# A block kernel with attention, a shared unit and routed experts: the second choice's rows of all eight batches added by their loading DMA, the first batch loaded in halves, and half of a shared unit moved ahead of the last product

## The chip, the cores and the metric

The kernel runs on one core of one Trainium2 chip. The metric is the device time of one execution in microseconds; a run's time is compared as the median of several executions.

## What is computed

The input `x` has 8 batches of 512 tokens with 128 features. After a layer norm `xn`, two branches are added to `x`:

```python
xn = layernorm(x)
# attention branch: q, k, v = MLP(xn) each (Linear 128x128, GELU, Linear 128x128)
scores = (q @ k.T) / sqrt(128 * 256) * tril(ones)      # no softmax
attn   = layernorm(scores @ v) * ln_w + ln_b
# feed-forward branch
a, g   = split(xn @ Ws1 + bs1)                          # shared unit, 256 wide
ys     = (a * gelu(g)) @ Ws2 + bs2
logits = (xn @ Wr + br) / 1.5                           # 12 experts
w      = softmax(top_2(logits))                         # two choices for each token
yr     = sum over the two choices of w_k * expert_k(xn) # expert: GEGLU, 384 wide
return x + attn + ys + yr
```

## The kernel before

All five engines run lists that are written out by hand, with semaphores between them. A tile is 128 tokens, a batch is four tiles, and `x_all` holds all 32 tiles in SBUF: it is the input at first and becomes the sum of everything at the end, when the stores read it.

**Head.** SP loads `x` in groups of batches (`load_x`, L300); the first two groups have one batch each. VectorE takes the statistics of each tile (`a_stats`, L648), GpSimd (POOL) takes the root (`a_root`, L395), VectorE and ScalarE normalize (`a_normal`), TensorE (PE) transposes (`transposes`, L1172), and ScalarE writes the transposed tiles twice, once as the high part `xT_hi`; VectorE writes the rest, `xT_lo` (`a_low`, L709). PE meanwhile runs 80 small matmuls on zeros, the loop `WARM` (L1169), ahead of its first transposes.

**Items.** 24 items, three for each batch (q, k, v), go through `hidden(m)` (three matmuls into bank 0 or 1), a GELU on ScalarE (`gelu`, L463, into `h_sb`) and `second(m)` (L1223). For v, the product `second` is written at L1235 and read by VectorE in `values` (L722). The router's logits, its two choices for each token and the places in the experts' regions are computed beside them, and POOL scatters each token's row twice into DRAM (`push`, L400). The ranks of the last group (`ranks(4)`) come just ahead of `second(23)`.

**Shared unit.** `shared_up(b, c)` is six matmuls of 512 columns in split precision (three for the gate, three for the other half), `shared_gate` (L519) the GELU on ScalarE, `shared_product(b, c)` (L883) the product on VectorE into `shared_act`, `shared_down(b)` (L1289) eight matmuls, which the profile shows as 16 records, and `add_shared(b)` (L906) the sum into `x_all`. The units of batches 0 to 2 follow the items, that of batch 3 and half of 4 surround the experts, and the rest is the tail. Then comes attention.

**Experts.** 43 tiles of 256 slots. The rows of a tile are loaded from DRAM (L343), go through the expert's matrices, and POOL scatters them, 128 at a time, to `result` in DRAM (`scatter_rows`, L412). The region of `result` for choice 0 and that for choice 1 each have a row for every token. Some of the 43 tiles hold no token; SP waits only for those that do (L365 to L368) and then loads results, while POOL still issues the scatters of the empty ones.

**Tail.** For batches 2, 3 and 0 (`LOADS`), one plain load on SP (L370) brings both choices, 512 KB, and VectorE adds them one after the other (`add_choice`, L1114). For batches 4, 1, 5, 6 and 7 (`ADDING_LOADS`), SP loads choice 0 (L372, 256 KB), and when it has landed POOL issues a load of choice 1 that adds into the same tile (L440, 256 KB); VectorE then adds the sum in one instruction (`add_both`, L1126). POOL's list has these five behind all its scatters. SP stores a batch when the counter `x_add` has reached its number in `SUMMED` (L375), and batch 7 in halves (`HALF_SUMMED`, L378). `DOWN_FREE` holds the numbers at which a bank of `shared_down` is free again. VectorE's list in the tail (L1131 to L1153) mixes these adds with the shared products, and each instruction waits for the one ahead of it in the list. `add_last(n)` (L1119) adds half n of batch 7's shared result.

Of the kernel before, what the change touches and what calls it, by code (L numbers as in the profile page):

```python
# [20 lines left out]
P = 128  # L21
BATCH, SEQ, D = 8, 512, 128
TOKENS = BATCH * SEQ
TPB = SEQ // P
# [56 lines left out]
EARLIER = AHEAD + 2 * BATCH  # L81
SUMMED = {2: EARLIER + 2, 3: EARLIER + 5, 0: EARLIER + 7, 4: EARLIER + 8, 1: EARLIER + 10, 5: EARLIER + 11, 6: EARLIER + 13}
HALF_SUMMED = (EARLIER + 15, EARLIER + 16)

DOWN_FREE = {6: EARLIER + 4, 7: EARLIER + 9}


LOADS = (2, 3, 0)
ADDING_LOADS = (4, 1, 5, 6, 7)
STORES = (2, 3, 0, 4, 1, 5, 6)  # L90
# [35 lines left out]
def block_kernel(nc, x, first_consts, route_consts, last_consts, bias_cols, bias_rows, w1, w2, ws1, ws2, expert1, expert2,  # L126
# [15 lines left out]
    with ctx:  # L142
# [3 lines left out]
        def sem(name):  # L146
            return ctx.enter_context(nc.semaphore(name))

        def sems(*names):
# [71 lines left out]
            "first_in", "route_in", "last_in", "cols_in", "rows_in", "w1_in", "w2_in", "shared_in")  # L221
        x_in = [sem(f"x_in{g}") for g in range(len(GROUPS))]
        a_two = [sem(f"a_two{g}") for g in range(len(GROUPS))]
        set_up, numbered, cast, w1_high, w1_low, ws1_high, ws1_low, q_bias, ln_bias = sems(
# [22 lines left out]
        def batch(ap, b):  # L247
            return ap[:, b * TPB:(b + 1) * TPB, :]

        def half(ap, n):  # L250
            return ap[:, n * TPB // 2:(n + 1) * TPB // 2, :]

# [46 lines left out]
        def _(sp):  # L299
            def load_x(g):  # L300
                sp.dma_start(x_all[:, tiles_of(g), :], x_tiled[:, tiles_of(g), :]).then_inc(x_in[g], 16)

            load_x(0)
            sp.dma_start(cst1[:, :], first_consts).then_inc(first_in, 16)
# [62 lines left out]
            for u in range(ROW_RING):  # L367
                sp.wait_ge(e_s[u], counts[ROW_RING - 1 - u])  # L368
            for b in LOADS:
                sp.dma_start(y_in_sb[b], result_tiled[:, :, b * TPB:(b + 1) * TPB, :]).then_inc(y_in[b], 16)  # L370
            for b in ADDING_LOADS:
# [71 lines left out]
        @block.scalar  # L443
        def _(act):
            act.wait_ge(set_up, 5)
            nc.scalar.activation(table_in[:, :], half_neg[:, 0:1], ACT.Gelu)
# [166 lines left out]
        def _(dve):  # L613
# [34 lines left out]
            def a_stats(g):  # L648
                at = tiles_of(g)
                dve.wait_ge(x_in[g], 16)  # L650
                for t in range(at.start, at.stop):
                    last = nc.vector.bn_stats(stats[:, t, :], x_all[:, t, :])
                last.then_inc(a_stat, 1)
# [459 lines left out]

            def add_choice(b, k):  # L1114
                dve.wait_ge(y_in[b], 16)
                dve.wait_ge(x_add, last_add[b])
                added(b, nc.vector.tensor_tensor(batch(x_all, b), batch(x_all, b), y_in_sb[b][:, k, :, :], ALU.add))

            def add_last(n):  # L1119
# [10 lines left out]

            add_choice(2, 0)  # L1131
            shared_product(4, 1)
            add_choice(2, 1)
            shared_product(5, 0)
            add_choice(3, 0)
            shared_product(5, 1)
            add_shared(4)
            add_choice(3, 1)
            add_choice(0, 0)
            shared_product(6, 0)  # L1140
            add_choice(0, 1)
            shared_product(6, 1)
            add_both(4)
            add_shared(5)
            add_both(1)
            shared_product(7, 0)
            add_both(5)
            shared_product(7, 1)
            add_shared(6)
# [6 lines left out]
        def _(pe):  # L1156
# [66 lines left out]
            def second(m):  # L1223
# [9 lines left out]
                else:  # L1233
                    for t in range(TPB):
                        last = mm(bank[2 + u][:, t * D:(t + 1) * D], h_sb[:, u, t * P:(t + 1) * P], w2_sb[:, n, :], start=True, stop=True)  # L1235
                    last.then_inc(b_o, 1)

            pe.wait_ge(first_in, 16)
            transposes(0)
# [9 lines left out]
            for m in range(ITEMS):  # L1249
# [5 lines left out]
                if m == 0:  # L1255
                    pe.wait_ge(cast, 1)
                    ranks(0)
                second(m)
                if m == 10:
# [9 lines left out]
                elif m == 22:  # L1269
                    ranks(4)  # L1270

            def shared_up(b, c):
                n = CS * b + c
                gate, to = shared_banks(b, c)
                at = slice(b * SEQ, (b + 1) * SEQ)
                if b and b != AHEAD - 1:
                    pe.wait_ge(d_gate, n - CS + 1)
                cols = slice(HS + c * P, HS + (c + 1) * P)
                split_mm(gate[:, :], ws1_hi[:, cols], ws1_lo[:, cols], xT_hi[:, at], xT_lo[:, at]).then_inc(d_g, 1)
                if b == AHEAD - 1:  # L1280
                    pe.wait_ge(c_out, BATCH - 2 + c)
                elif (b, c) == (AHEAD, 0):
                    pe.wait_ge(c_out, BATCH)
                elif b:
                    pe.wait_ge(d_act, n - CS + 1)
                cols = slice(c * P, (c + 1) * P)
                split_mm(to[:, :], ws1_hi[:, cols], ws1_lo[:, cols], xT_hi[:, at], xT_lo[:, at]).then_inc(d_a, 1)

# [53 lines left out]

            pe.wait_ge(ws1_low, 1)
            pe.wait_ge(a_hi, BATCH)
            for b in range(AHEAD - 1):
                for c in range(CS):
                    shared_up(b, c)
                if b:
                    shared_down(b - 1)
# [119 lines left out]
```

## Time and profile before

| | us |
|---|---|
| median of three runs | 291.29 |
| lowest, highest | 290.45, 291.59 |
| the profiled execution's own time | 291.03 |
| its span in the profile | 288.9 |
| PE busy | 281.6 |
| VectorE (DVE) busy | 234.7 |
| ScalarE (ACT) busy | 203.5 |
| GpSimd (POOL) busy | 165.6 |

The span is what the profiler sees between the first and the last instruction; the execution's own time has some 2 us around it. Busy time of matmuls is modelled and overlaps, so a busy PE may still wait for a moment between two stages. POOL's time is mostly the issuing of indirect DMAs.

### The profile page before, as it was taken

The numbers are of one execution on the slowest core, as the hardware profiler recorded it, in microseconds if no ns is written. First come the engines' busy times: TensorE is split into PE (matmuls) and PEld (weight loads), VectorE is DVE, ScalarE is ACT, GpSimd is POOL, SyncE is SP. The second block draws the span as 40 slices with busy tenths as digits, with TensorE's granted clock in tenths as the row PEclk, the third lists the DMA queues.
The fourth block names the chain that finished last, engine by engine and source line by source line (L and its number), as shares of the span: only waits on it lengthen the run. The fifth ranks groups of instructions, "written<-read, shape, count | busy, mean of one in ns | idle before, by whom it ended". The sixth has DMA issues, their size and how long they took to land.

```text
span 288.9 us, 7004 instructions
## 1 busy us (share of the span) xinstructions
PE 281.6 (97%) x2211; PEld 264.0 (91%) x2211; DVE 234.7 (81%) x704; ACT 203.5 (70%) x447; POOL 165.6 (57%) x171
## 2 busy tenths in 40 slices
PE   8999999999999999999999999999999999999994
PEld 8777777689999999999999999999999999999883
DVE  4999995775676849887989898888989898976694
ACT  3697788651223447899999999999998998886330
POOL 3357777777777503677655555555555555555830
PEclk9999999999999999999999999999999999999999
DMA  6925654115459340587787877788787887757898
GB/s 204 301 80 167 198 186 131 48 58 168 144 177 349 113 112 3 146 280 234 267 252 252 248 257 256 240 274 254 246 251 231 252 269 253 240 189 253 277 196 231
DMA packets 40628, 59.85 MB, mean 207 GB/s; under 512 B 5456, under 2 KB 24528, under 8 KB 40368
## 3 DMA queue, kind: packets, MB, share of 16 engines
q1 hardware_dynamic: 35072, 48.13, 54.7%
q0 software_dynamic: 5520, 11.28, 12.2%
q8 instruction: 17, 0.28, 0.4%
q14 instruction: 19, 0.16, 0.2%
HBM read 45.24 MB, written 15.17 MB: 209 GB/s over the span
## 4 chain that ended last, share of the span: by engine, by line
PE 91%; DVE 4%; ACT 1%; DMA 1%; issue 1%; POOL 0%; DVEq 0%; POOLq 0%
PE bank L1385 20%; PE bank L1160 13%; PE bank L1161 13%; PE bank L1162 13%; PE bank L1232 5%; PE bank L1304 4%; PE bank L1360 3%; PE bank L1338 3%; PE bank L1235 3%; PE bank L1315 2%; PE bank L1209 2%; PE bank L1188 2%; PE bank L1340 2%; PE bank L1210 2%; PE bank L1217 2%; PE bank L1329 2%
## 5 line engine op out<-in xcount | busy, mean ns | idle before, releaser
L415 POOL DMA_INDIRECT result<-h_sb,wide x86 | 85.7, 997 | 66.7 <-ACT h_sb L573 52.4
L1160 PE MATMUL bank<-parts_hi,xT_hi 128*128 128x256 f32 x258 | 83.0, 322 | 0.2 <-DVE parts_lo L1048 0.2
L1385 PE MATMUL bank<-down,wide 128*128 128x128 f32 x516 | 78.4, 275 | 0.0
L409 POOL DMA_INDIRECT slot_x<-wide,slot x64 | 62.7, 980 | 21.6 <-issue 19.2
L567 ACT ACTIVATE gate_sb<-bank,down 128x256 f32<-128x256 f32 x129 | 61.3, 475 | 19.2 <-PE bank L1162 18.1
L1162 PE MATMUL bank<-parts_hi,xT_lo 128*128 128x256 f32 x258 | 72.8, 282 | 0.0
L1161 PE MATMUL bank<-parts_lo,xT_hi 128*128 128x256 f32 x258 | 72.6, 281 | 0.0
L1385 PEld LDWEIGHTS bank<-down,wide 128*128 128x128 f32 x516 | 68.2, 191 | 0.3 <-DVE wide L1054 0.2
L1054 DVE SCALAR_TENSOR_TENSOR wide<-bank,down,gate_sb 128x256 f32<-128x256 f32 x129 | 61.5, 477 | 3.5 <-ACT gate_sb L567 1.8
L1160 PEld LDWEIGHTS bank<-parts_hi,xT_hi 128*128 128x128 f32 x258 | 49.2, 191 | 0.6 <-DVE parts_lo L1048 0.6
L1161 PEld LDWEIGHTS bank<-parts_lo,xT_hi 128*128 128x128 f32 x258 | 49.1, 190 | 0.0
L1162 PEld LDWEIGHTS bank<-parts_hi,xT_lo 128*128 128x128 f32 x258 | 48.7, 189 | 0.0
L1043 DVE TENSOR_TENSOR xT_lo<-up,xT_hi 128x768 fp32r<-128x768 f32 x43 | 41.0, 953 | 0.0
L554 ACT ACTIVATE xT_hi<-up 128x768 fp32r<-128x768 f32 x43 | 36.0, 837 | 0.0
L1062 DVE TENSOR_TENSOR h_sb<-bank,down 128x256 f32<-128x256 f32 x43 | 18.3, 425 | 16.8 <-PE bank L1385 16.7
L573 ACT ACTIVATE h_sb<-h_sb,wide 128x128 f32<-128x128 f32 x86 | 29.7, 400 | 1.6 <-DVE h_sb L1062 1.6
L524 ACT ACTIVATE gate_sb<-bank,bcol 128x512 f32<-128x512 f32 x16 | 11.0, 689 | 15.6 <-PE bank L1162 15.6
L468 ACT ACTIVATE h_sb<-bank,bcol 128x512 f32<-128x512 f32 x24 | 16.5, 687 | 6.8 <-PE bank L1232 6.4
L1048 DVE TENSOR_TENSOR parts_lo<-bank,parts_hi 128x256 fp32r<-128x256 f32 x43 | 17.8, 413 | 2.4 <-ACT parts_hi L558 2.4
L558 ACT ACTIVATE parts_hi<-bank 128x256 fp32r<-128x256 f32 x43 | 16.2, 377 | 1.4 <-PE bank L1360 1.4
L1360 PE MATMUL bank<-cst,wide 128*128 128x128 f32 x86 | 16.4, 272 | 0.0
L1232 PE MATMUL bank<-h_sb,w_sb 128*128 128x512 f32 x32 | 16.3, 597 | 0.0
(134 smaller groups left out, 482.1 us busy)
## 6 DMA issues: line engine op xcount, KB each, us to landing
up<-in_expert SPq DMA_DIRECT2D x43, 384.0 KB, 3.4
down<-in_expert SPq DMA_DIRECT2D x43, 259.0 KB, 4.1
wide<-slot_x SPq DMA_DIRECT2D x43, 132.0 KB, 3.2
out<-x_all SPq DMA_DIRECT2D x7, 256.0 KB, 5.5
slot_x<-in_pads SPq DMA_DIRECT2D x12, 132.0 KB
x_all<-in_x SPq DMA_DIRECT2D x3, 512.0 KB, 6.1
wide<-wide SPq DMA_DIRECT2D x3, 512.0 KB, 3.9
kT_all<-result SPq DMA_DIRECT2D x3, 512.0 KB, 5.1
```

Of the source, the lines that this page charges most:

```text
L409: nc.gpsimd.indirect_dma_start(slot_x, bass.IndirectOffsetOnAxis(ap=slot[:, k, t:t + 1], axis=0), wide[k][:, t, :], None).then_inc(pushed[ ...
L415: nc.gpsimd.indirect_dma_start(result, bass.IndirectOffsetOnAxis(ap=xs_sb[j % ROW_RING][:, s, D:D + 1].bitcast(u32), axis=0), ys_sb[:, j % ...
L554: nc.scalar.activation(e1_hi[j % 2], e1_sb[k][:, :], ACT.Copy).then_inc(e_whi, 1)
L567: nc.scalar.activation(egate[:, m % 4, :], bank[UP_BANKS[m % 4]][:, 0:SLOTS], ACT.Gelu, bias=e2_sb[j % WEIGHT_RING][:, CR + c:CR + c + 1]) ...
L573: nc.scalar.activation(ys_sb[:, j % RESULT_RING, n, :], ys_sb[:, j % RESULT_RING, n, :], ACT.Copy, scale=xs_sb[j % ROW_RING][:, n, D + 1:D ...
L1043: nc.vector.tensor_tensor(e1_lo[j % 2], e1_sb[j % WEIGHT_RING][:, :], e1_hi[j % 2].bitcast(fp32), ALU.subtract).then_inc(e_lo, 1)
L1054: nc.vector.scalar_tensor_tensor(eact[:, j % 2, c, :], bank[UP_BANKS[m % 4]][:, SLOTS:2 * SLOTS], e2_sb[j % WEIGHT_RING][:, c:c + 1], egat ...
L1160: mm(dst, w_high, x_high, start=True, stop=False)
L1161: mm(dst, w_high, x_low, start=False, stop=False)
L1162: return mm(dst, w_low, x_high, start=False, stop=True)
L1232: mm(bank[2 + u][:, :], w2_sb[:, n, :], h_sb[:, u, :], start=True, stop=True).then_inc(b_o, 1)
L1385: last = mm(bank[u][:, s * D:(s + 1) * D], eact[:, u, c, s * P:(s + 1) * P], e2_sb[j % WEIGHT_RING][:, W_DOWN + c * D:W_DOWN + (c + 1) * D ...
```

## The change

It has three parts.

1. `LOADS` is gone, and `ADDING_LOADS` holds all eight batches, in the order 2, 3, 0, 4, 1, 5, 6, 7. SP loads only choice 0 of each, POOL issues eight adding loads in place of five, and VectorE has one add for each batch (`add_both`). VectorE's list of the tail is written anew, and the numbers of `SUMMED`, `HALF_SUMMED` and `DOWN_FREE` follow it.
2. The first batch of `x` is loaded in two halves of two tiles: the first on SP, the second on ScalarE's queue, ahead of everything else there. VectorE waits for the second ahead of its third tile.
3. `shared_up(0, 0)`, both halves of the six matmuls, is moved from behind the items to a place ahead of `second(23)`, behind `ranks(4)`'s position in the list.

```diff
-SUMMED = {2: EARLIER + 2, 3: EARLIER + 5, 0: EARLIER + 7, 4: EARLIER + 8, 1: EARLIER + 10, 5: EARLIER + 11, 6: EARLIER + 13}
+SUMMED = {2: EARLIER + 2, 3: EARLIER + 3, 0: EARLIER + 4, 4: EARLIER + 6, 1: EARLIER + 7, 5: EARLIER + 8, 6: EARLIER + 10}
...
-LOADS = (2, 3, 0)
-ADDING_LOADS = (4, 1, 5, 6, 7)
+ADDING_LOADS = (2, 3, 0, 4, 1, 5, 6, 7)
...
-            load_x(0)
+            sp.dma_start(half(x_all, 0, TPB), half(x_tiled, 0, TPB)).then_inc(x_in[0], 16)
...
-            for b in LOADS:
-                sp.dma_start(y_in_sb[b], result_tiled[:, :, b * TPB:(b + 1) * TPB, :]).then_inc(y_in[b], 16)
...
+            nc.scalar.dma_start(half(x_all, 1, TPB), half(x_tiled, 1, TPB)).then_inc(x_half, 16)
             act.wait_ge(set_up, 5)
...
                 for t in range(at.start, at.stop):
+                    if t == TPB // 2:
+                        dve.wait_ge(x_half, 16)
                     last = nc.vector.bn_stats(stats[:, t, :], x_all[:, t, :])
...
+                if m == ITEMS - 1:
+                    pe.wait_ge(ws1_low, 1)
+                    pe.wait_ge(a_hi, BATCH)
+                    shared_up(0, 0)
                 second(m)
...
             for b in range(AHEAD - 1):
                 for c in range(CS):
-                    shared_up(b, c)
+                    if b or c:
+                        shared_up(b, c)
```

VectorE at the end of its list, before: `L1117` is `add_choice`, `L889` a shared product, `L909` `add_shared`, `L1129` `add_both`, `L1124` a half of `add_last`.

```order
L1117 TENSOR_TENSOR x_all<-x_all,kT_all 128x512 x2
L889 SCALAR_TENSOR_TENSOR shared_act<-bank,bcol,gate_sb 128x512
L1117 TENSOR_TENSOR x_all<-x_all,kT_all 128x512
L889 SCALAR_TENSOR_TENSOR shared_act<-bank,bcol,gate_sb 128x512
L1129 TENSOR_TENSOR x_all<-x_all,v_all 128x512
L909 TENSOR_TENSOR x_all<-x_all,bank 128x512
L1129 TENSOR_TENSOR x_all<-x_all,kT_all 128x512
L889 SCALAR_TENSOR_TENSOR shared_act<-bank,bcol,gate_sb 128x512
L1129 TENSOR_TENSOR x_all<-x_all,v_all 128x512
L889 SCALAR_TENSOR_TENSOR shared_act<-bank,bcol,gate_sb 128x512
```

The same engine and place now, from batch 6's first product to batch 7's second; `L1124` is now `add_both`.

```order
L889 SCALAR_TENSOR_TENSOR shared_act<-bank,bcol,gate_sb 128x512
L1124 TENSOR_TENSOR x_all<-x_all,kT_all 128x512
L889 SCALAR_TENSOR_TENSOR shared_act<-bank,bcol,gate_sb 128x512
L1124 TENSOR_TENSOR x_all<-x_all,kT_all 128x512 x2
L909 TENSOR_TENSOR x_all<-x_all,bank 128x512
L1124 TENSOR_TENSOR x_all<-x_all,v_all 128x512
L889 SCALAR_TENSOR_TENSOR shared_act<-bank,bcol,gate_sb 128x512
L1124 TENSOR_TENSOR x_all<-x_all,kT_all 128x512
L889 SCALAR_TENSOR_TENSOR shared_act<-bank,bcol,gate_sb 128x512
```

Every add that now stands between two products is one of an accumulating load: the first product of batch 7 has four of them ahead of it, where it had those of batches 4 and 1, and the second has five, where it had three.

POOL at the end of its list, before (`L415` the scatters, `L440` the accumulating loads):

```order
L415 DMA result<-h_sb,wide 14080x128 x80
L440 DMA v_all<-result 128x512
L440 DMA kT_all<-result 128x512
L440 DMA v_all<-result 128x512 x3
L142 UNCONDITIONAL_BRANCH
```

and now (`L412` and `L437`):

```order
L412 DMA result<-h_sb,wide 14080x128 x80
L437 DMA kT_all<-result 128x512 x3
L437 DMA v_all<-result 128x512
L437 DMA kT_all<-result 128x512
L437 DMA v_all<-result 128x512 x3
L140 UNCONDITIONAL_BRANCH
```

The three loads of batches 2, 3 and 0 are new and stand ahead of the five.

PE around `second(23)` now: `L1224` is `second` of items 21 and 22, `L1188` to `L1191` the ranks, `L1152` to `L1154` the shared unit's matmuls, `L1227` `second(23)`.

```order
L1224 MATMUL bank<-h_sb,w_sb 128x512 x2
L1188 MATMUL bank<-marks,before 128x96
L1189 MATMUL bank<-cum,ones 128x96
L1191 MATMUL bank<-cum,ones 128x12
L1152 MATMUL bank<-xT_hi,ws_hi 128x512
L1153 MATMUL bank<-xT_lo,ws_hi 128x512
L1154 MATMUL bank<-xT_hi,ws_lo 128x512
L1152 MATMUL bank<-xT_hi,ws_hi 128x512
L1153 MATMUL bank<-xT_lo,ws_hi 128x512
L1154 MATMUL bank<-xT_hi,ws_lo 128x512
L1227 MATMUL bank<-w_sb,h_sb 128x128 x4
```

Before, the product of item 23 stood directly behind the ranks, and the six matmuls behind it.

## Rows read from the trace of the kernel before

**Rows 1.** The page: the span, and each engine's busy us, share and instructions.
```profile
span 288.9 us, 7004 instructions
...
PE 281.6 (97%) x2211; PEld 264.0 (91%) x2211; DVE 234.7 (81%) x704; ACT 203.5 (70%) x447; POOL 165.6 (57%) x171
```
**Rows 2.** Waits of PE over the span: us in total, times, longest.
```profile
PE bank L1235 <- ACT h_sb L468: 0.4, 1, 0.4
```
**Rows 3.** Timeline of the tail: start us, us, engine, line, operation, tiles, count.
```profile
271.06 13.63 SPq L375 DMA_DIRECT2D out<-x_all  x7
...
272.24 1.00 POOL L440 DMA_DIRECT2D v_all<-result  x1
...
280.82 3.73 PE L1304 MATMUL bank<-ws_sb,shared_act 128*128 128x128 f32 x32
281.28 0.75 DVE L889 SCALAR_TENSOR_TENSOR shared_act<-bank,bcol,gate_sb 128x512 f32<-128x512 f32 x1
282.81 0.69 DVE L909 TENSOR_TENSOR x_all<-x_all,bank 128x512 f32<-128x512 f32 x1 [0.78 <-PE bank L1304]
283.60 1.29 DVE L1129 TENSOR_TENSOR x_all<-x_all,v_all 128x512 f32<-128x512 f32 x2
284.99 0.95 DVE L1124 TENSOR_TENSOR x_all<-x_all,bank 128x256 f32<-128x256 f32 x2
```
**Rows 4.** The accumulating loads' line, `L440`: durations in ns, and us from issue to landing.
```profile
L440 POOL DMA_DIRECT2D v_all<-result x4: 1004/1783/2303, 272.2 to 274.6; - x4
...
DMA to landing us min/median/max: 4.5/7.2/9.3
```
**Rows 5.** The same line, 272.2 to 272.8 us: the first accumulating load alone.
```profile
DMA to landing us min/median/max: 4.5/4.5/4.5
```
**Rows 6.** Windows of 2 us: window, length, busy per engine, PEclk, DMA share, GB/s.
```profile
269.00:271.00 2.00, 2.00 (x10) 1.63 (x10) 1.31 (x3) 1.28 (x3) 1.66 (x2) 1.00 1.01 378
275.00:277.00 2.00, 2.00 (x14) 1.77 (x13) 2.00 (x5) 0.84 (x2) 1.86 (x3) 1.00 0.99 161
...
283.00:285.00 2.00, 1.56 (x14) 1.36 (x13) 1.79 (x4) 0.00 (x0) 0.00 (x0) 1.00 1.13 338
```
**Rows 7.** DMA queues, 275 to 277 us: packets, MB, share of 16 engines.
```profile
q0 software_dynamic: 175, 0.32, 99.4%
```
**Rows 8.** DMA queues, 275 to 283 us.
```profile
q0 software_dynamic: 647, 1.17, 84.0%
q1 hardware_dynamic: 1092, 0.55, 24.2%
```
**Rows 9.** The chain that ended last, its first piece: start us, us, what.
```profile
0.73 2.81 DMA x_all<-in_x
```
**Rows 10.** Windows again, in the head.
```profile
2.60:3.00 0.40, 0.40 (x7) 0.40 (x5) 0.00 (x0) 0.00 (x0) 0.00 (x0) 1.00 1.08 324
```
**Rows 11.** Timeline of the head, 1 to 11 us.
```profile
1.36 6.46 PEld L1166 LDWEIGHTS bank<-zeros 128*128 128x128 f16 x80 [1.36 <-issue]
...
3.64 0.87 DVE L652 BATCH_NORM_STATS2 stats<-x_all 128x6 f32<-128x128 f32 x4 [3.64 <-DMA x_all<-in_x]
...
7.82 0.42 PEld L1178 LDWEIGHTS bank<-cst,wide 128*128 128x128 f32 x4
...
9.01 0.59 ACT L461 ACTIVATE xT_hi<-bank 128x512 fp32r<-128x512 f32 x1
...
10.02 0.68 DVE L712 TENSOR_TENSOR xT_lo<-s_all,xT_hi 128x512 fp32r<-128x512 f32 x1
```
**Rows 12.** Timeline around item 23, 58 to 61 us.
```profile
58.14 1.16 PE L1235 MATMUL bank<-w_sb,h_sb 128*128 128x128 f32 x8 [0.38 <-ACT h_sb L468]
...
59.33 0.69 DVE L725 TENSOR_TENSOR v_all<-bank,brow 128x512 f32<-128x512 f32 x1
...
60.86 0.75 DVE L889 SCALAR_TENSOR_TENSOR shared_act<-bank,bcol,gate_sb 128x512 f32<-128x512 f32 x1 [0.83 <-ACT gate_sb L524]
```
**Rows 13.** Timeline at the experts' start: the first row loads and their first reader.
```profile
101.08 5.84 SPq L343 DMA_DIRECT2D wide<-slot_x  x6
...
105.97 0.38 PE L1360 MATMUL bank<-cst,wide 128*128 128x128 f32 x2
```

More of the change, by code:

```diff
@@ L81 @@
 EARLIER = AHEAD + 2 * BATCH
-SUMMED = {2: EARLIER + 2, 3: EARLIER + 5, 0: EARLIER + 7, 4: EARLIER + 8, 1: EARLIER + 10, 5: EARLIER + 11, 6: EARLIER + 13}
-HALF_SUMMED = (EARLIER + 15, EARLIER + 16)
-DOWN_FREE = {6: EARLIER + 4, 7: EARLIER + 9}
-LOADS = (2, 3, 0)
-ADDING_LOADS = (4, 1, 5, 6, 7)
+SUMMED = {2: EARLIER + 2, 3: EARLIER + 3, 0: EARLIER + 4, 4: EARLIER + 6, 1: EARLIER + 7, 5: EARLIER + 8, 6: EARLIER + 10}
+HALF_SUMMED = (EARLIER + 12, EARLIER + 13)
+DOWN_FREE = {6: EARLIER + 1, 7: EARLIER + 5}
+ADDING_LOADS = (2, 3, 0, 4, 1, 5, 6, 7)
 STORES = (2, 3, 0, 4, 1, 5, 6)
@@ L222, in block_kernel @@
         x_in = [sem(f"x_in{g}") for g in range(len(GROUPS))]
+        x_half = sem("x_half")
         a_two = [sem(f"a_two{g}") for g in range(len(GROUPS))]
@@ L248, in batch, with half @@
             return ap[:, b * TPB:(b + 1) * TPB, :]
-        def half(ap, n):
-            return ap[:, n * TPB // 2:(n + 1) * TPB // 2, :]
+        def half(ap, n, tiles=TPB):
+            return ap[:, n * tiles // 2:(n + 1) * tiles // 2, :]
         def tiles_of(g):
@@ L1112, in _ @@
             expert_rows(EXPERT_TILES - 1)
[L1114 to L1117, printed above, removed]
             def add_last(n):
@@ L1129, in add_both @@
                 added(b, nc.vector.tensor_tensor(batch(x_all, b), batch(x_all, b), y_in_sb[b][:, 0, :, :], ALU.add))
-            add_choice(2, 0)
             shared_product(4, 1)
-            add_choice(2, 1)
             shared_product(5, 0)
-            add_choice(3, 0)
             shared_product(5, 1)
             add_shared(4)
-            add_choice(3, 1)
-            add_choice(0, 0)
             shared_product(6, 0)
-            add_choice(0, 1)
+            add_both(2)
             shared_product(6, 1)
+            add_both(3)
+            add_both(0)
+            add_shared(5)
             add_both(4)
-            add_shared(5)
+            shared_product(7, 0)
             add_both(1)
-            shared_product(7, 0)
+            shared_product(7, 1)
             add_both(5)
-            shared_product(7, 1)
             add_shared(6)
@@ L1236, in second, with shared_up @@
                     last.then_inc(b_o, 1)
+            def shared_up(b, c):
+                n = CS * b + c
+                gate, to = shared_banks(b, c)
+                at = slice(b * SEQ, (b + 1) * SEQ)
+                if b and b != AHEAD - 1:
+                    pe.wait_ge(d_gate, n - CS + 1)
+                cols = slice(HS + c * P, HS + (c + 1) * P)
+                split_mm(gate[:, :], ws1_hi[:, cols], ws1_lo[:, cols], xT_hi[:, at], xT_lo[:, at]).then_inc(d_g, 1)
+                if b == AHEAD - 1:
+                    pe.wait_ge(c_out, BATCH - 2 + c)
+                elif (b, c) == (AHEAD, 0):
+                    pe.wait_ge(c_out, BATCH)
+                elif b:
+                    pe.wait_ge(d_act, n - CS + 1)
+                cols = slice(c * P, (c + 1) * P)
+                split_mm(to[:, :], ws1_hi[:, cols], ws1_lo[:, cols], xT_hi[:, at], xT_lo[:, at]).then_inc(d_a, 1)
             pe.wait_ge(first_in, 16)
@@ L1270, in _ @@
                     ranks(4)
[L1272 to L1287, printed above, removed]
             def shared_down(b):
@@ L1341, in attend @@
                 last.then_inc(c_o, 1)
-            pe.wait_ge(ws1_low, 1)
-            pe.wait_ge(a_hi, BATCH)
             for b in range(AHEAD - 1):
                 for c in range(CS):
-                    shared_up(b, c)
+                    if b or c:
+                        shared_up(b, c)
                 if b:
```

## The prediction

> **What bounds the kernel now.** I read the page first: the profiled execution spans 288.9 us, and PE is busy for 281.6 of it [rows 1], so whatever leaves PE's own sequence alone can only move the head and the tail. PE's waits are next: after the warm-up only a few short ones are left, and one of them, 0.4 us for ScalarE's `h_sb` in front of `L1235`, lies where the change works [rows 2]. Then the timeline of the tail [rows 3]: POOL issues the first accumulating load at 272.24, PE ends at 284.55 (280.82 plus 3.73), VectorE adds the shared result of batch 6 at 282.81, the accumulated rows of batches 6 and 7 from 283.60, and the two halves of batch 7's shared result until 285.94. From the start of batch 7's add (the second of the pair, 0.61 behind the first, at 284.21) to the end of the span are 4.7 us of adds, last stores and their landing.
>
> How near the accumulating loads already are to that end is seen at their own line: issued from 272.2 to 274.6, they land 4.5 to 9.3 us later [rows 4]. The first has the 4.5 [rows 5], so it lands at 276.7; the last has the 9.3 and lands at 283.9, only 0.3 before its add starts. So the five land 7.2/4 = 1.80 us apart on average, although they are issued 0.6 apart. What holds them back is the DMA engines. A stretch in which plain loads lead moves 378 GB/s, one in which only accumulating loads run moves 161 GB/s, one of nearly only stores 338 GB/s, all with the 16 engines fully busy [rows 6]. In the slow stretch queue q0, POOL's, alone takes 99.4% of the engines [rows 7]. A batch is 0.262 MB: 0.69 us of all engines as a plain load, **1.63 us as an accumulating one**, 0.78 us as a store.
>
> **The tail, part by part.** The change removes three adds of about 0.65 us from VectorE (the pair at 283.60 takes 1.29 [rows 3]). VectorE is not what the tail lacks: PE fixes 282.81, and no more than 0.8 us lies between the last matmul (284.55) and the last half-add as it could be (its second half could start at 284.65 and starts near 285.5). It also removes the second choice's half from three plain loads; these are issued while POOL still has scatters to issue, and no add waits for them at the end, so that saving is worth nothing.
>
> It adds three accumulating loads, in front of the five that are there, on POOL's queue. They can't start before 272.24, since POOL first has to issue its last scatters. The last of eight therefore lands behind seven others. I take the measured spacing: 276.7 + 7 x 1.80 = 289.3. That replaces 283.9; batch 7's add then starts at 289.3 in place of 284.21, and with the same 4.7 us behind it the span ends at 294.0: **+5.1 us**. The lower bound is the spacing with no store between them: 276.7 + 7 x 1.63 = 288.1, or +3.9. The upper bound lets a store in behind each: 1.63 + 0.78 = 2.41 apart. The mixed stretch did better than that sum: 1.17 MB of q0 and 0.55 MB of q1 in 8 us [rows 8] would cost 7.3 + 1.6 = 8.9 us by the two prices, a tenth more than it took. So 0.9 x 7 x 2.41 = 15.2 and the last lands at 291.9, +7.7. I take the middle value because it is measured on just this mixture.
>
> A second sum, by work: the engines stay full from about 274 to the end. Three more accumulating loads are 4.9 us, and the store of batch 2, which was issued at 271.06, ahead of the crowd [rows 3], now falls into it: 0.8. Together 5.7, less a tenth: 5.1. Both sums agree.
>
> VectorE's in-order list makes PE wait too. `shared_product(7, 0)` now stands behind the add of batch 4 (fourth accumulating load, near 282.1) and `shared_product(7, 1)` behind that of batch 1 (fifth, near 283.9). The last product ends near 285.4 instead of 282.0 [rows 3], and PE's last sixteen matmul records, the down product of batch 7, end near 287.3. That is 2 us ahead of 289.3, so it costs nothing in the likeliest case; it would cost 2.7 us if the loads were fast. The other stores queue on SP behind their sums and are mostly still to be moved when the last load lands (four or five of 0.78 us, 3.7 us): that fits within the 4.7 us.
>
> **The head.** The first load is issued at 0.73 and lands 2.81 us later [rows 9]. In halves on two queues, the statistics of two tiles can overlap the landing of the other two: at best half of the 0.87 us, 0.4. But between 2.6 and 3.0 us the 16 engines are already full at 324 GB/s [rows 10], so the first half doesn't come much earlier while the other shares them. I take 0.2, bounds 0 and 0.4. More can't pass: the warm-up matmuls end exactly where the first transposes load (1.36 + 6.46 = 7.82), and `xT_hi` is ready at 9.60 whatever x does, only 0.4 before `L712` uses it at 10.02 [rows 11]. ScalarE's own issue comes ahead of its table load, with nothing of the path waiting behind it yet. The Trainium skill ("DMA: Bandwidth & Descriptors", "Issuing engines are not separate DMA queues") says that DMAs of different engines run on the same 16 engines and that starting them from several saves only issue time. By that this term would be 0 and the forecast 0.2 higher; the full engines of rows 10 speak for it.
>
> **The shared unit moved ahead.** Six matmuls (`shared_up(0, 0)`) go in front of `second(23)`. PE idles 0.38 us there, up to 58.14 [rows 12]; the six need nothing later than ScalarE's read of bank 0, which `second(22)` already waited for. Their 1.4 us cover the wait: -0.4, bounds -0.2 and -0.5. `values(7)` on VectorE comes about 1 us later, near 60.1 instead of 59.3, and ends at 60.8, just when the first shared product starts now, 60.86 [rows 12]; so it delays nothing. The gain isn't lost at the experts' start: the row loads start at 101.08 behind POOL's scatters, land within some 3 us, and PE reads the first at 105.97 [rows 13], which leaves over 1 us for 0.6.
>
> **Sum.** -0.2 - 0.4 + 5.1 = +4.5 us on the profiled execution's own 291.03: 295.5. The median of the three runs is 0.26 above that execution, so I forecast 295.8.
>
> **Rivals.** (1) *Faster.* The spacing of 1.80 may be how POOL feeds the queue, not what the engines can do; were an accumulating load as cheap as a plain one (0.69), the last would land at 281.5 and PE would set the end. The freed adds then bring up to 0.8, with the head's 0.6: 289.9. Decisive is whether the eighth lands before about 283. Against it stands that q0 fills the engines alone [rows 7] and that POOL issues five in 2.4 us [rows 4]. 6%. (2) *No change.* The eighth lands at 284 to 286, as only part of the price shows: 291.3. Same evidence against it. 6%. (3) *Cheaper accumulation.* At twice a plain load, 2 x 0.69 = 1.38, the last lands at 286.4 and the forecast is 295.8 - 2.9 = 292.9; PE's end at 287.3 with one half-add and the stores behind it would then bound it at about the same time. Against it, rows 6 give a ratio of 2.4. 10%. The Trainium skill ("Collectives: The Full Stack", "The bandwidth ceiling: the fold count and why AG ≠ RS ≠ AR") says that an adding DMA pays for two source reads on the same ring, so half the rate; the trace agrees in direction, and has it worse. (4) *Stores between all loads*, the +7.7 bound: 298.4. For it: stores now become ready one by one just as the loads land. 10%. My forecast has the remaining 68%.
>
> **Range and chances.** A measurement of this kernel can tell about 0.5%, or 1.5 us, from no change. Case (4) and the likeliest case with bounds (+3.9 - 0.9 and +7.7 - 0.2) span 294.3 to 298.8; I cut at 298.4 and go down to 293.2 for most of case (3). Outside lie (1), (2) and the rims, under 2 in 10. Faster 0.06 from (1), same 0.06 from (2), slower 0.88.
>
> **What would show it.** Right: eight accumulating loads, the last landing near 289 and some 1.8 us apart; VectorE waiting for DMA in front of the adds of batches 4, 1, 5, 6, 7; PE waiting some 3 us for `shared_act` ahead of its last sixteen matmuls; stores landing late in a row; no wait of PE in front of the last `second`; everything up to 58 us earlier by about 0.2, and from there to 265 by about 0.6. Wrong: a last landing before 286, a q0 rate well above 161 GB/s, or an end that follows PE's last matmul directly.

## The result, and the profile after

The changed kernel takes **294.95 us** (median of 4 runs, 294.77 to 295.64); the kernel before had 291.44 beside it. The ratio is 1.012 [1.0095, 1.0145], so the change costs 3.5 us, between 2.8 and 4.2. The profiled execution is the longest of the four: 295.64 us of its own, with a span of 293.8 where the other three have 292.9 to 293.2.

The page of the changed kernel, its first lines, to be read beside [rows 1]:

```profile
span 293.8 us, 7002 instructions
...
PE 282.3 (96%) x2211; PEld 264.9 (90%) x2211; DVE 233.4 (79%) x701; ACT 203.1 (69%) x447; POOL 168.4 (57%) x174
```

The span has grown by 4.9 us and PE's busy time by 0.7 (the warm-up, below). PE no longer sets the end. What does is in the chain that ended last, from 270 us on (start us, us, what):

```profile
270.88 0.96 POOL result L412
271.83 1.92 POOL kT_all L437 x2
...
275.79 12.37 DMA v_all<-result
...
288.18 0.70 DVE x_all L1124
```

First POOL's last scatter, then POOL issuing the accumulating loads one behind the other, and then one DMA, that of batch 7's accumulating load, for 12.4 us; nothing else stands between 275.8 and 288.2. The timeline of the tail, the counterpart of [rows 3], gives the waits along it:

```profile
278.40 0.69 DVE L1124 TENSOR_TENSOR x_all<-x_all,kT_all 128x512 f32<-128x512 f32 x1 [1.02 <-DMA kT_all<-result]
...
284.06 0.74 DVE L889 SCALAR_TENSOR_TENSOR shared_act<-bank,bcol,gate_sb 128x512 f32<-128x512 f32 x1
284.86 2.05 PE L1300 MATMUL bank<-ws_sb,shared_act 128*128 128x128 f32 x16 [2.10 <-DVE shared_act L889]
285.04 0.69 DVE L1124 TENSOR_TENSOR x_all<-x_all,v_all 128x512 f32<-128x512 f32 x1 [0.23 <-DMA v_all<-result]
...
288.18 0.69 DVE L1124 TENSOR_TENSOR x_all<-x_all,v_all 128x512 f32<-128x512 f32 x1 [0.87 <-DMA v_all<-result]
288.97 0.95 DVE L1119 TENSOR_TENSOR x_all<-x_all,bank 128x256 f32<-128x256 f32 x2
289.42 0.91 SPq L375 DMA_DIRECT2D out<-x_all  x2
```

The two halves of batch 7's shared result start at 288.97, although PE had them ready at 286.91 (284.86 + 2.05): they stand behind the last accumulated add. PE's own wait of 2.1 us for `shared_act` is long over by then. Seven of the eight adds (`L1124`) wait for their DMA. Their line, the counterpart of [rows 4], and under it the line of the seven stores:

```profile
L437 POOL DMA_DIRECT2D kT_all<-result x4: 998/1436/2288, 271.8 to 274.1; - x4
L437 POOL DMA_DIRECT2D v_all<-result x4: 1933/2820/3351, 273.6 to 275.8; - x4
...
  DVE x_all L1124: 4.1, 7
...
DMA to landing us min/median/max: 4.2/8.8/12.4
```
```profile
L372 SPq DMA_DIRECT2D out<-x_all x7: 372/690/2343, 276.7 to 288.1; - x7
...
DMA to landing us min/median/max: 3.7/7.3/10.6
```

The first load, issued at 271.83, has the 4.2 us and lands at 276.0; the last, issued at 275.8, has the 12.4 and lands at 288.2. That is 12.2 us for seven steps, **1.74 apart** on average. The steps are not equal. The issue times and the times to landing of the single loads put the landings at 276.0, 278.4, 280.0, 281.8, 283.4, 285.0, 286.6 and 288.2: 2.4 us for the first step, and 1.6 for each of the others. The stores take up to 10.6 us to land, where the longest took 7.7 before. Windows of 2 us (columns as in [rows 6]) show the engines full, at about the rate of [rows 6] for accumulating loads until 281, and at a higher one from then on. The stores come in at that time, but they are not all of it: the kernel with the stores held, below, shows the loads alone getting faster there too.

```profile
275.00:277.00 2.00, 2.00 (x14) 1.77 (x13) 1.73 (x3) 0.83 (x2) 2.00 (x5) 1.00 1.06 167
277.00:279.00 2.00, 2.00 (x16) 1.84 (x15) 0.98 (x2) 0.02 (x1) 2.00 (x3) 1.00 1.02 153
279.00:281.00 2.00, 2.00 (x11) 1.68 (x10) 1.04 (x3) 1.33 (x2) 0.14 (x1) 1.00 0.95 153
281.00:283.00 2.00, 1.76 (x16) 1.57 (x15) 1.48 (x3) 0.03 (x1) 0.00 (x0) 1.00 1.11 215
```

The head and item 23, the counterparts of [rows 11] and [rows 12]:

```profile
1.36 7.30 PEld L1158 LDWEIGHTS bank<-zeros 128*128 128x128 f16 x80 [1.36 <-issue]
...
3.37 0.87 DVE L652 BATCH_NORM_STATS2 stats<-x_all 128x6 f32<-128x128 f32 x4 [3.37 <-DMA x_all<-in_x]
...
7.25 0.52 ACT L485 ACTIVATE parts_hi<-w_sb 128x384 fp32r<-128x384 f32 x1 [4.52 <-DMA w_sb<-in_w]
...
7.68 0.86 ACT L449 ACTIVATE wide<-x_all,shift,rstd 128x128 f32<-128x128 f32 x2
...
8.66 0.42 PEld L1170 LDWEIGHTS bank<-cst,wide 128*128 128x128 f32 x4
```
```profile
58.04 0.21 PE L1188 MATMUL bank<-marks,before 128*128 128x96 f16 x1
...
59.63 1.05 PE L1227 MATMUL bank<-w_sb,h_sb 128*128 128x128 f32 x8
...
60.44 0.47 PE L1152 MATMUL bank<-xT_hi,ws_hi 128*128 128x512 f32 x1
```

The statistics start 0.27 us earlier than before, but the first transposes load at 8.66 instead of 7.82. Two things are late enough for that. The 80 warm-up matmuls took 7.30 us in place of 6.46 and end at 8.66. And the weights `w_sb` landed late: ScalarE's `parts_hi` starts at 7.25, and ScalarE's half of the normalizing, which stands behind it, ends at 8.54. The trace of before has `parts_hi` here:

```profile
6.01 0.52 ACT L487 ACTIVATE parts_hi<-w_sb 128x384 fp32r<-128x384 f32 x1 [3.79 <-DMA w_sb<-in_w]
```

In the kernel with three accumulating loads (below), whose warm-up was over at 7.82, the late weights alone were enough:

```profile
7.21 0.52 ACT L486 ACTIVATE parts_hi<-w_sb 128x384 fp32r<-128x384 f32 x1 [4.99 <-DMA w_sb<-in_w]
...
8.62 0.42 PEld L1179 LDWEIGHTS bank<-cst,wide 128*128 128x128 f32 x4 [0.80 <-issue]
```

The ranks start at 58.04, 0.56 later than before (57.48). From there the moved unit brings more than that back: the next unit of the shared expert, `shared_up(0, 1)`, starts at 60.44, where the trace of before has it at 60.52. At 260 us the two executions are level (SP's first load of `result` starts at 260.88, before at 260.87). All of the 4.9 us of this pair of spans therefore arises behind it, in the tail.

### The profile page after: what moved, and what is told of

The parts are those of the page before. It is cut to its first block, busy times and chain, and to the rows that moved or that the text cites. A ratio compares the mean times of both kernels' runs of the same rounds, so it can differ in the third digit from the quotient of the medians.

```text
span 293.8 us, 7002 instructions
## 1 busy us (share of the span) xinstructions
PE 282.3 (96%) x2211; PEld 264.9 (90%) x2211; DVE 233.4 (79%) x701; ACT 203.1 (69%) x447; POOL 168.4 (57%) x174
## 4 chain that ended last, share of the span: by engine, by line
PE 88%; DMA 4%; POOL 3%; DVE 2%; ACT 1%; issue 1%; POOLq 0%; DVEq 0%; ACTq 0%
PE bank L1380 19%; PE bank L1152 12%; PE bank L1153 12%; PE bank L1154 12%; PE bank L1224 5%; DMA v_all<-result 4%; PE bank L1355 3%; PE bank L1334 3%; PE bank L1158 3%; PE bank L1300 2%; PE bank L1227 2%; PE bank L1201 2%; PE bank L1180 2%; PE bank L1311 2%; PE bank L1202 2%; PE bank L1336 2%
## 5 line engine op out<-in xcount | busy, mean ns | idle before, releaser
L412 POOL DMA_INDIRECT result<-h_sb,wide x86 | 85.3, 992 | 66.7 <-ACT h_sb L571 52.4
L1152 PE MATMUL bank<-parts_hi,xT_hi 128*128 128x256 f32 x258 | 83.0, 322 | 0.2 <-DVE parts_lo L1048 0.2
L1154 PE MATMUL bank<-parts_hi,xT_lo 128*128 128x256 f32 x258 | 72.7, 282 | 0.0
L1152 PEld LDWEIGHTS bank<-parts_hi,xT_hi 128*128 128x128 f32 x258 | 49.2, 191 | 0.6 <-DVE parts_lo L1048 0.6
L1154 PEld LDWEIGHTS bank<-parts_hi,xT_lo 128*128 128x128 f32 x258 | 48.6, 189 | 0.0
L1300 PEld LDWEIGHTS bank<-ws_sb,shared_act 128*128 128x128 f32 x128 | 15.3, 192 | 2.7 <-DVE shared_act L889 2.3
L1300 PE MATMUL bank<-ws_sb,shared_act 128*128 128x128 f32 x128 | 15.7, 276 | 2.1 <-DVE shared_act L889 2.1
```

Of the source, the lines that this page charges most:

```text
L412: nc.gpsimd.indirect_dma_start(result, bass.IndirectOffsetOnAxis(ap=xs_sb[j % ROW_RING][:, s, D:D + 1].bitcast(u32), axis=0), ys_sb[:, j % ...
L1152: mm(dst, w_high, x_high, start=True, stop=False)
L1154: return mm(dst, w_low, x_high, start=False, stop=True)
L1300: last = mm(to[:, t * D:(t + 1) * D], shared_act[:, b % 2, c, t * P:(t + 1) * P], ws2_sb[:, c, :], start=(c == 0), stop=(c == CS - 1))
```

## The experiments

The theory (A in the expectations): an accumulating load costs the 16 DMA engines more than twice a plain one, eight in a row fill them until 288, and the end follows the last landing; VectorE's order and PE's wait don't matter. The rivals: POOL's queue or its issuing is slow whatever it moves; the products behind the adds delay PE and so the end; the stores do it.

### The three parts apart

**Part 1 alone** (parts 2 and 3 undone in the changed kernel):

```diff
-            sp.dma_start(half(x_all, 0, TPB), half(x_tiled, 0, TPB)).then_inc(x_in[0], 16)
+            load_x(0)
...
-                if m == ITEMS - 1:
-                    pe.wait_ge(ws1_low, 1)
-                    pe.wait_ge(a_hi, BATCH)
-                    shared_up(0, 0)
                 second(m)
```

> Part 1 alone: eight adding loads, the first batch in one load and the shared unit where it was. Theory A (the adding loads fill the DMA engines, and the eighth lands late): the whole loss of the change and the gain of the other parts given up, so +4.0 to +5.5 us against the kernel before, 295.5 to 297.0; the eight land 1.7 to 1.8 us apart, the last near 288.5. Rival B (the loss of the change lies in the head, where w1 landed at 7.2 us instead of 5.9 and the warm-up took 7.3 us): then this kernel is within 1 us of the kernel before.

Measured: 295.66 us against 291.68, ratio 1.0127 [1.0103, 1.015]: +4.0, between 3.0 and 4.4. Its first load lands at 272.1 + 4.3 = 276.4, its last at 276.1 + 12.0 = 288.1, 1.67 apart, just below the 1.7 to 1.8 that was expected. The whole loss lies in this part, and not in the head.

**The halves alone** (part 2 in the kernel before):

```diff
-            load_x(0)
+            sp.dma_start(half(x_all, 0, TPB), half(x_tiled, 0, TPB)).then_inc(x_in[0], 16)
...
+            nc.scalar.dma_start(half(x_all, 1, TPB), half(x_tiled, 1, TPB)).then_inc(x_half, 16)
...
+                    if t == TPB // 2:
+                        dve.wait_ge(x_half, 16)
```

> Part 2 alone: the first batch of x in two halves on two queues. Theory A (the late w1 and the long warm-up in the changed kernel's profile are chance of that execution): statistics start 0.2 to 0.3 us earlier than 3.64, warm-up again near 6.5 us, time -0.3 to 0.0 us against the kernel before. Rival B (the second queue pushes w1 and the second group of x back): w1 lands 1 us later here too, `hidden` starts 0.4 to 0.8 us later, time +0.3 to +0.8 us.

Measured: 291.57, ratio 0.9986 [0.9968, 1.0003]. The statistics start at 3.52 (before 3.64), the warm-up took 6.04, and the first transposes load at 7.71 (before 7.82): a tenth of a microsecond, half of what was expected, and the times don't resolve it. The weights land as before (`parts_hi` starts at 6.10, before at 6.01), so the second queue did not push them back here.

**The moved unit alone** (part 3 in the kernel before):

```diff
+                if m == ITEMS - 1:
+                    pe.wait_ge(ws1_low, 1)
+                    pe.wait_ge(a_hi, BATCH)
+                    shared_up(0, 0)
                 second(m)
...
             for b in range(AHEAD - 1):
                 for c in range(CS):
-                    shared_up(b, c)
+                    if b or c:
+                        shared_up(b, c)
```

> Part 3 alone: shared_up(0, 0) ahead of second(23). Theory A: PE's wait of 0.38 us goes, the first matmul of shared_up(0, 1) comes 0.4 to 0.6 us earlier than 60.52, and the time falls by 0.4 to 0.6 us. Rival B: the delayed values(7) or the rows' landing gives it back before the experts, and the time is the same within 0.2 us.

Measured: 290.73, ratio 0.9971 [0.9951, 0.9992]: -0.2 to -1.4 us. In its timeline around item 23:

```profile
57.44 0.21 PE L1196 MATMUL bank<-marks,before 128*128 128x96 f16 x1
...
57.56 0.47 PE L1160 MATMUL bank<-xT_hi,ws_hi 128*128 128x512 f32 x1
...
59.03 1.05 PE L1235 MATMUL bank<-w_sb,h_sb 128*128 128x128 f32 x8
...
59.84 0.47 PE L1160 MATMUL bank<-xT_hi,ws_hi 128*128 128x512 f32 x1
```

From the ranks to the next unit it is 2.40 us (57.44 to 59.84) where it was 3.04 (57.48 to 60.52). So the move is worth **0.64 us**: 0.54 between the ranks and the next matmul (57.48 to 58.14 in [rows 12], now 57.44 to 57.56), of which the profile calls only 0.38 a wait, and 0.10 between the product's start and the next matmul (58.14 to 59.05 in the trace of before, now 59.03 to 59.84). It arrives: SP's first load of `result` starts at 260.28 instead of 260.87, 0.59 earlier.

**Parts 2 and 3 together** (the two edits above in the kernel before):

> Parts 2 and 3 together, without part 1 (the tail as before). Theory A (tail is the whole loss): the sum of e1 and e2, -0.3 to -0.8 us against the kernel before, and about 4.5 us faster than the changed kernel. Rival B (the halves cost what the move gains): within 0.2 us of the kernel before.

Measured: 290.88, ratio 0.9972 [0.9951, 0.9992]. The halves add nothing to the move that can be measured. Between them, +4.0 for part 1 and -0.8 for parts 2 and 3 give +3.2; the whole change has +3.5.

### What in part 1 costs the time

**Plain loads in the same places** (the changed kernel without the adding, so that choice 0's rows are missing from its result):

```diff
                 nc.gpsimd.dma_start(y_in_sb[b][:, 0, :, :], result_tiled[:, 1, b * TPB:(b + 1) * TPB, :],
-                                    accum_op=ALU.add).then_inc(y_both[b], 16)
+                                    ).then_inc(y_both[b], 16)
```

> The changed kernel with the same eight loads on POOL's queue, but plain: choice 1's rows overwrite choice 0's, so the sum over the two choices is left out. Theory A (the adding itself is what fills the DMA engines): the loads land 0.6 to 0.9 us apart, the last before 281, PE's last matmuls follow without the 2.1 us wait, and the time is 289.5 to 291.0, 4 to 5 us below the changed kernel. Rival B (POOL's queue or its issuing sets the pace): still about 1.7 us apart, last landing near 288, time within 1 us of the changed kernel, 294 to 296.

Measured: 289.75, ratio 0.9937 [0.9914, 0.996]; 5.2 us below the changed kernel. POOL's line:

```profile
L437 POOL DMA_DIRECT2D kT_all<-result x4: 546/576/607, 271.3 to 273.5; - x4
L437 POOL DMA_DIRECT2D v_all<-result x4: 546/548/553, 273.0 to 275.1; - x4
...
DMA to landing us min/median/max: 3.4/5.9/6.5
```

The first lands at 271.3 + 3.4 = 274.7; the last is issued at 275.1 and lands 6.4 us later, near 281.6, against 288.2. That is 0.98 apart, a little more than the 0.6 to 0.9 that was expected. Queue, order of the list, bytes and waits are the same; only the adding is gone. So neither POOL's queue nor VectorE's order makes the loss, and the chain that ends last runs along PE until 282.2 and over VectorE's adds from there. The issues themselves have also shrunk, from 1.0 to 3.4 us each to 0.55.

**No store among the loads** (every store of a batch waits for the last accumulated add):

```diff
-                sp.wait_ge(x_add, SUMMED[b])
+                sp.wait_ge(x_add, HALF_SUMMED[0] - 1)
```

> The changed kernel with all stores held back until the last accumulated batch is added. Theory A (an adding load takes all 16 engines for 1.5 to 1.65 us by itself, stores between them add the rest): the eight land 1.50 to 1.65 us apart, the last at 286.5 to 287.5, about 1 us earlier than with stores; the stores then take 8 x 0.78 us behind it and the time rises to 297.5 to 299. Rival B (the stores set the spacing): under 1.3 us apart, last landing below 285.5.

Measured: 298.18, ratio 1.023 [1.0206, 1.0255]. The loads' line in this kernel, the windows, and queue q0 from 277 to 281 us and from 281 to 285:

```profile
L437 POOL DMA_DIRECT2D v_all<-result x4: 1922/2806/3335, 273.4 to 275.6; - x4
...
DMA to landing us min/median/max: 4.4/8.3/10.8
```
```profile
277.00:279.00 2.00, 2.00 (x15) 1.82 (x14) 0.61 (x2) 0.23 (x1) 1.93 (x3) 1.00 1.20 160
279.00:281.00 2.00, 2.00 (x12) 1.70 (x11) 1.43 (x3) 1.15 (x2) 0.00 (x0) 1.00 0.88 157
281.00:283.00 2.00, 1.56 (x14) 1.37 (x13) 2.00 (x4) 0.00 (x0) 0.00 (x0) 1.00 1.13 206
283.00:285.00 2.00, 0.94 (x8) 0.95 (x9) 2.00 (x4) 0.00 (x0) 0.00 (x0) 1.00 1.11 202
```
```profile
q0 software_dynamic: 347, 0.63, 104.0%
```
```profile
q0 software_dynamic: 447, 0.82, 112.4%
```

The last load lands at 275.6 + 10.8 = 286.4, the first at 276.0: 1.49 apart, both just outside of what was expected (1.50 to 1.65, and 286.5 to 287.5). So stores mixed in cost the changed kernel 0.25 per load on average, 1.8 us over the seven. Here too the steps are unequal: 2.8 us for the first, and 1.3 each from there (278.8 to 286.4 in six steps), where the changed kernel has 1.6. Accumulating loads alone move 157 to 160 GB/s until 281, as [rows 6] had it, and then 202 to 206: a batch of 0.262 MB costs 1.66 us in the first stretch (4 us x 0.262 / 0.63) and 1.28 in the second (4 x 0.262 / 0.82). Against the 0.69 of a plain load that is 2.4 and 1.9 times. Yet the kernel is 3.2 us slower than the changed one: from the last add (286.46) to the end of the span (296.4) it takes 9.9 us where the changed kernel takes 5.6 (288.18 to 293.8). Stores among the loads are therefore worth more than they cost.

**Both products of batch 7 ahead of the adds of batches 4 and 1** (PE no longer waits; the loads stay):

```diff
-            add_both(4)
             shared_product(7, 0)
-            add_both(1)
             shared_product(7, 1)
+            add_both(4)
+            add_both(1)
```

> The changed kernel with both products of batch 7 ahead of the adds of batches 4 and 1 on VectorE. Theory A (PE's wait of 2.1 us for batch 7's second product is covered by the late eighth load): PE's last product starts 1.3 to 1.9 us earlier, near 283, the eighth load still lands near 288, and the time stays at 294.9, within 0.5 us. Rival B (the wait sets the end together with the loads): 1 to 1.6 us faster, 293.3 to 294.

Measured: 294.91, the median of five executions (a sixth, of 725.72 us, is left out), ratio 1.0119 [1.0093, 1.0146]. Its tail:

```profile
280.32 1.47 DVE L889 SCALAR_TENSOR_TENSOR shared_act<-bank,bcol,gate_sb 128x512 f32<-128x512 f32 x2
...
280.74 3.73 PE L1300 MATMUL bank<-ws_sb,shared_act 128*128 128x128 f32 x32
...
287.67 0.69 DVE L1124 TENSOR_TENSOR x_all<-x_all,v_all 128x512 f32<-128x512 f32 x1 [0.72 <-DMA v_all<-result]
```

PE is done at 284.5 instead of 286.9, and the time is that of the changed kernel within the interval, since the last load lands at 287.6 anyhow. The 2.1 us of PE's wait were covered; the expected gain of 1 to 1.6 us, had the wait set the end, isn't there.

### Fewer accumulating loads

If each of them costs the engines a plain load's time once more, the better direction is the other one. The counters (`SUMMED` and the like) follow the new order in both kernels. **Four**: part 3 in the kernel before, batch 4 loaded plain, and the accumulated adds of 6 and 7 ahead of `add_shared(6)`:

```diff
-LOADS = (2, 3, 0)
-ADDING_LOADS = (4, 1, 5, 6, 7)
+LOADS = (2, 3, 0, 4)
+ADDING_LOADS = (1, 5, 6, 7)
...
+            add_choice(4, 0)
...
-            add_both(4)
+            add_choice(4, 1)
...
-            add_shared(6)
             add_both(6)
             add_both(7)
+            add_shared(6)
```

> The kernel before with the shared unit moved (part 3) and one adding load less instead of three more: batches 2, 3, 0 and 4 by plain loads of both choices, 1, 5, 6 and 7 adding, and the accumulated rows of 6 and 7 added ahead of add_shared(6). Theory A (the number of adding loads behind 272 us sets their last landing, until PE's end does): the last lands near 282, add_shared(6) stays at 282.8 less the move's 0.6, the last half-add ends 0.8 us earlier than 285.94, time 0.5 to 1.0 us below e2, 289.7 to 290.3. Rival B (VectorE's extra add delays a product and PE): equal to e2 or up to 0.5 us slower.

Measured: **289.07**, ratio 0.992 [0.9902, 0.9938]: -1.8 to -2.9 us. Its tail:

```profile
280.30 3.73 PE L1308 MATMUL bank<-ws_sb,shared_act 128*128 128x128 f32 x32
...
281.28 1.28 DVE L1128 TENSOR_TENSOR x_all<-x_all,v_all 128x512 f32<-128x512 f32 x2
...
284.07 0.42 DVE L1123 TENSOR_TENSOR x_all<-x_all,bank 128x256 f32<-128x256 f32 x1 [0.47 <-PE bank L1308]
```

The last load lands at 273.5 + 8.3 = 281.8, and the last half-add (284.07) now waits for PE's last matmul (284.03) and for nothing else; before, it started near 285.5, 0.9 behind PE. PE sets the end again. Between the two profiled executions PE ends 0.5 earlier (the moved unit), and what is left behind it has shrunk from 4.35 us (288.9 less 284.55) to 2.87 (286.9 less 284.03). With the unit moved and five accumulating loads, part 3 alone, it is still 4.34 (288.3 less 283.96).

The kernel is 1.7 us faster than part 3 alone (290.73), where 0.5 to 1.0 was expected. How that divides between the load less and the new order wasn't measured. The traces speak for the two being needed together: with five, the last load lands at 283.6 and its add starts at 283.6, so another order couldn't bring it forward; and in the old order both adds stand behind `add_shared(6)`, at 282.21, whenever the loads land.

**Three** (batch 1 plain too, with its two adds in VectorE's list):

```diff
-LOADS = (2, 3, 0, 4)
-ADDING_LOADS = (1, 5, 6, 7)
+LOADS = (2, 3, 0, 4, 1)
+ADDING_LOADS = (5, 6, 7)
```

> As e7 with three adding loads (5, 6, 7) and batch 1 plain as well, one VectorE add more. Theory A: the last adding load lands near 280, which buys nothing more than e7, since PE ends the kernel; VectorE has 0.65 us more to do ahead of batch 7's second product, so the time is that of e7 to 0.5 us above. Rival B (landings still decide): 0.5 us below e7.

Measured: 289.05, ratio 0.9912 [0.9893, 0.9931], the same. The last load lands at 281.4, not near 280, and the last half-add waits for PE's last matmul as with four. Once PE is the bound, a load less is worth nothing more.

**The head again, on the kernel with four**: the halves (the edit of part 2), a warm-up of 64 matmuls instead of 80 (`WARM = 64`), and both.

> e7 (four adding loads, shared unit moved) with the first batch in halves. Theory A (halves start the statistics 0.1 to 0.4 us earlier, which reaches the end only where the warm-up and the landing of w1 allow it): 0 to 0.3 us below e7, 288.8 to 289.2. Rival B (the halves delay the following loads): 0.2 to 0.6 us above e7.

> e7 with 64 warm-up matmuls in place of 80. Theory A (executions whose matmuls speed up late end the 80 only at 8.7 us and lose up to 0.6 us there): the slow executions go, the spread narrows and the median falls by 0 to 0.4 us. Rival B (shorter warm-up leaves the first real matmuls at the slow rate): 0.3 us slower or more.

> e7 with both: halves and 64 warm-up matmuls. Theory A: now nothing but the landings bounds the head, 0.2 to 0.6 us below e7, 288.5 to 288.9. Rival B: equal to e7, as the landings of w1 and of the third group of x bound the head anyway.

Measured: 288.97 (ratio 0.9921 [0.9896, 0.9946]), 289.06 (0.9917 [0.9893, 0.9941]) and 288.77 (0.9911 [0.9888, 0.9934]). None can be told from the 289.07 without them, and the shorter warm-up didn't narrow the spread (288.64 to 289.73, with 80 matmuls 288.76 to 289.64). In the profile of the first, the transposes load at 7.56 where the kernel with four has them at 7.83: in this pair, with a short warm-up in both (5.94 and 6.09 us), the halves bring 0.27 in that place, and it is too little to time. In the profile of the second, the 64 matmuls are over at 6.93, and yet the transposes load only at 8.46, as the weights landed late (`parts_hi` at 7.05). So the warm-up isn't all that bounds the head.

## Why the prediction was right, and where it was off

The forecast of 295.8 us lies 0.85 above the median, its range holds it, and the mechanism was the one named. That it came so close is in part luck, since errors in its terms cancelled. By its own steps:

- **An accumulating load has a price on the engines of its own; eight land 1.80 apart.** Shown. The spacing is 1.74 in the changed kernel, 1.67 with part 1 alone, and with the adding taken away nothing of the loss is left. The Trainium skill ("Collectives: The Full Stack", "The bandwidth ceiling: the fold count and why AG ≠ RS ≠ AR") says of the adding step of a ring that it reads two sources and so has half the rate; the measured 1.9 times of the second stretch agrees, the 2.4 times of the first does not.
- **The eighth lands at 289.3.** It landed at 288.2: the first 0.7 earlier (276.0 for 276.7, of which 0.4 is POOL, which is done with its scatters sooner), and 7 x 0.06 for the spacing. The mean of 1.80 hid two parts. In the trace of before the five land at 276.7, 279.1, 280.7, 282.2 and 283.9: one step of 2.4, then 1.6 each. Carried over seven steps as one of 2.4 and six of 1.6 it gives 12.0 us; 12.2 was measured and 12.6 forecast.
- **The lower bound, 7 x 1.63 with no store between.** The price was too high for the later loads: with no store between them the eighth lands at 286.4, 1.7 below the bound's 288.1 (0.7 of it because the first lands sooner). The changed kernel reaches the bound's number, 288.2, with stores between. So rival (3) was half right: from the second load on they land 1.3 apart by themselves, and the stores bring that to 1.6. A rate of q0 well above 161 GB/s, which the prediction lists as a sign of being wrong, is there in the kernel with the stores held (202 to 206 from 281 us on).
- **4.7 us behind the last add.** It is 5.6. This is the second size that was off: the stores had piled up behind the loads further than the "four or five" that I let fit within the 4.7. Held stores, at 9.9 us, show what this stretch depends on. Of -1.1 and +0.9 most cancels, which is luck.
- **The tail's term, +5.1, is the mis-sized one.** Part 1 alone cost 4.0 [3.0, 4.4]. Between the two profiled executions it is 4.6 (295.64, for part 1 alone and for the whole change alike, less 291.03); the other 0.6 is that the execution the sum was made against was a quick one. The median of the kernel before over 29 further runs is 291.68, 0.65 above it, and not the 0.26 of three runs.
- **VectorE's order makes PE wait, 3 us, at no cost.** The wait is 2.1 us, since the loads landed earlier, and the reordered kernel shows that it costs nothing.
- **The halves, -0.2.** This step missed in the changed kernel's profile, where "everything up to 58 earlier by about 0.2" reads 0.6 later. In that execution both the warm-up and the landing of the weights were late, and either alone accounts for the transposes at 8.66. The late weights also come without the halves (7.21 with three accumulating loads, 7.05 with the 64 warm-up matmuls). The long warm-up of over 7 us doesn't: see the last section. So it stays open whether the halves have a part in it. In the times the term is -0.1 [-0.9, +0.1]. The Trainium skill ("DMA: Bandwidth & Descriptors", "Issuing engines are not separate DMA queues") has several issuing engines save issue time alone; the times agree with that zero, while the first statistics start at 3.34 to 3.60 in the eight profiles with halves and at 3.64 to 3.87 in the six without.
- **The shared unit, -0.4.** The right mechanism, too small: 0.64 in the timeline, and -0.95 [-1.4, -0.2] in the medians. `values(7)` comes at 60.12 with the moved unit alone, where near 60.1 was foretold, and delays nothing: the first shared product behind it starts at 60.73, before at 60.86. In the changed kernel all of it is later by the head's 0.6.

Of the rivals, the faster one (a plain load's price) is what the kernel with plain loads shows: 289.75, against 289.9 worked out for it. It is what the change would be worth if adding were free. Its last landing, 281.6 for 281.5, agrees by luck: the loads start to land 2.0 us earlier (274.7 for 276.7) and are further apart (0.98 for 0.69).

## What to carry to other kernels

An add that a DMA does is not free: it is moved from VectorE, which had time here, to DMA engines that had none, at 1.3 to 1.7 us for each 0.262 MB instead of 0.7. Before more loads are made to add, count what the queue has to do after the moment from which it may start, and compare that with the end of the engine that sets the end; here four fit, once VectorE's order lets them be added early, and eight don't. And an estimate from one execution is worth as much as that execution is typical: look for how far its own time is from the median before a sum of tenths is built on it.

## What was not expected of the hardware

- **Accumulating loads get cheaper in the course of the burst**: with no stores about, 157 to 160 GB/s until 281 us and 202 to 206 from then on, with packets of the same size (0.63 MB in 347 of them, 0.82 MB in 447). POOL's issuing ends near 279, PE's matmuls later. What the change goes with wasn't tried and stays open.
- **Issuing them grows dear**: POOL's instructions for the eight take from 1.0 to 3.35 us, the later the longer, and 0.55 each when the same loads are plain.
- **The warm-up's length varies from execution to execution**: the same 80 matmuls on zeros took 5.74 to 6.46 us in the five profiles without the halves, and in the seven with them 5.72, 5.94 and 6.04, and 7.06, 7.23, 7.23 and 7.30, the last in the changed kernel; 64 of them took 5.57 without and 6.29 with. Windows of 2 us from 1.3 on (columns as in [rows 6]) show where it lies, in the changed kernel and in the one with plain loads:

```profile
1.30:3.30 2.00, 1.91 (x19) 1.94 (x20) 0.00 (x0) 1.42 (x2) 0.71 (x2) 1.00 0.63 184
3.30:5.30 2.00, 2.00 (x22) 2.00 (x21) 1.83 (x12) 0.00 (x0) 0.01 (x1) 1.00 0.87 242
5.30:7.30 2.00, 2.00 (x21) 2.00 (x20) 1.60 (x11) 0.05 (x1) 1.02 (x1) 1.00 0.98 283
```
```profile
1.30:3.30 2.00, 1.91 (x19) 1.94 (x20) 0.00 (x0) 1.41 (x2) 0.71 (x2) 1.00 0.64 182
3.30:5.30 2.00, 2.00 (x32) 2.00 (x31) 1.70 (x12) 0.00 (x0) 0.00 (x0) 1.00 0.95 263
```

  The one keeps to 21 or 22 matmuls in 2 us until 7.3, the other has 32 between 3.3 and 5.3 already; both had been busy alike, and the granted clock reads 1.00 in every row. The two have the same code there, halves and all, so the halves alone don't make the warm-up long; but all four of over 7 us have them, and fourteen profiles are too few to tell chance from a share of theirs. What starts the faster pace wasn't settled. As the changed kernel's other three spans are 0.6 to 0.9 us shorter than the profiled one, they may well have had a shorter warm-up; that is argued, not shown.
